# A ring of five stacked units, projections one step earlier, and weights loaded by stage

**Profile.** How to read it: one execution, slowest core, us unless ns; L and a number is a source line. 1 busy time by engine, 2 the same in 40 slices (tenths; PEclk the granted TensorE clock), 3 DMA queues, 4 the chain that set the end, 5 groups by cost and what they waited for, 6 DMA issues and landing times. The chain is left out here.

```text
span 1607.5 us, 28520 instructions
## 1 busy us (share of the span) xinstructions
PE 1297.7 (81%) x9212; PEld 1058.4 (66%) x9212; DVE 1032.0 (64%) x2837; ACT 795.2 (49%) x1946; POOL 591.6 (37%) x973
## 2 busy tenths in 40 slices
PE   1788978899499999999564788864916899779998
PEld 1677755799378888887343566643914777658887
DVE  3666745346487777778586678853335676478776
ACT  1244544110487777777351444542301454457886
POOL 5355650000254444444334010126055666632222
PEclk9998979799699999999786889986956999789999
DMA  6432300000730000000005323201113333022120
GB/s 209 54 47 44 41 2 1 1 1 1 244 98 5 4 5 4 1 2 1 0 1 136 47 46 46 41 11 42 35 35 50 51 51 44 2 54 61 52 60 14
DMA packets 63101, 66.14 MB, mean 41 GB/s; under 512 B 8219, under 2 KB 55260, under 8 KB 62316
## 3 DMA queue, kind: packets, MB, share of 16 engines
q1 hardware_dynamic: 61196, 60.71, 17.9%
q0 software_dynamic: 1760, 3.61, 1.0%
HBM read 31.42 MB, written 12.58 MB: 27 GB/s over the span
## 5 line engine op out<-in xcount | busy, mean ns | idle before, releaser
L2700 POOL TENSOR_SCALAR L_pn<-L_pn,L_rs 128x256 f32<-128x256 f32 x128 | 138.6, 1083 | 191.8 <-DVE L_rs L2722 189.1
L565 DVE TENSOR_REDUCE L_mx<-bank 128x2 f32<-128x384 f32 x256 | 138.9, 552 | 84.4 <-PE bank L322 83.1
L444 ACT ACTIVATE L_pt<-bank 128x384 f32<-128x384 f32 x256 | 124.7, 492 | 131.2 <-PE bank L333 123.4
L507 POOL TENSOR_SCALAR_AFFINE_SELECT L_pt<-L_pt 128x254 f32<-128x254 f32 x256 | 105.1, 411 | 133.7 <-ACT L_pt L444 132.2
L322 PE MATMUL bank<-L_k_stack,L_q_stack 128*128 128x192 f32 x512 | 138.4, 357 | 0.0
L2656 ACT ACTIVATE L_pn<-bank,L_nm 128x256 f32<-128x256 f32 x256 | 119.4, 474 | 23.3 <-DVE L_nm L2745 23.3
L312 PE MATMUL bank<-window_mask,identb 128*128 128x384 bf16 x256 | 92.0, 359 | 48.1 <-DMA L_k_stack<-L_parts 22.4
L2124 DVE TENSOR_TENSOR F_hl<-F_hs,F_hh 128x512 fp32r<-128x512 f32 x128 | 102.1, 823 | 36.1 <-ACT F_hh L2061 35.8
L333 PE MATMUL bank<-L_q_stack,L_k_stack 128*128 128x192 f32 x512 | 106.1, 294 | 6.0 <-DMA L_q_stack<-L_sh 5.6
L1084 DVE TENSOR_REDUCE L_mx<-bank 128x2 f32<-128x512 f32 x128 | 85.5, 681 | 35.2 <-PE bank L799 34.6
L513 POOL TENSOR_SCALAR_AFFINE_SELECT L_pt<-L_pt 128x254 f32<-128x254 f32 x256 | 105.0, 411 | 0.0
(11 more groups left out here) (453 smaller groups left out, 3657.9 us busy)
## 6 DMA issues: line engine op xcount, KB each, us to landing
L_q_stack<-L_parts SPq DMA_DIRECT2D x144, 64.0 KB
L_k_stack<-L_parts SPq DMA_DIRECT2D x144, 64.0 KB
expert_rows<-clear_row SPq DMA_DIRECT2D x8, 1024.0 KB, 10.5
F_gb<-gate_rows SPq DMA_DIRECT2D x32, 256.0 KB, 4.1
L_ct<-in_ctxT SPq DMA_DIRECT2D x32, 128.0 KB, 3.3
place_early<-in_F_W SPq DMA_DIRECT2D x2, 2048.0 KB, 10.7
place_middle<-in_F_W SPq DMA_DIRECT2D x2, 2048.0 KB, 14.1
place_early<-in_F_W SPq DMA_DIRECT2D x1, 1536.0 KB
```

Source lines behind the costliest of these rows:

```text
L444: act.activation(pt[:, n % PR, :, :], src, ACT.Exp, scale=scale).then_inc(p_ready, 1)
L507: g.affine_select(out=far, in_=far, compare_op=ALU.is_ge, fill=0.0, base=-1, pattern=[[WINDOW, TPB], [-1, P - 1]], channel_multiplier=1).t ...
L565: v.tensor_reduce(mx[:, u % 2, h, :], NPS[n % 2][:, 0:TPB * W].rearrange("p (t n) -> p t n", t=TPB), AX.X, ALU.max).then_inc(max_ready, 1)
L2700: g.tensor_scalar(pn[:, n % 4, 0, :], pn[:, n % 4, 0, :], rs[:, n % 4, 0:1], None, ALU.mult).then_inc(norm0_ready, 1)
```

**Old kernel.**

- median of three runs: 1613.3 us (1612.61 to 1616.3)
- profiled execution, its own time: 1609.27 us
- span of that execution in the trace: 1607.5 us
- PE busy: 1297.7 us (81% of the span)
- PEld busy: 1058.4 us (66%)
- DVE busy: 1032.0 us (64%)
- ACT busy: 795.2 us (49%)
- POOL busy: 591.6 us (37%)
- PE busy, 44 to 240 us (first attention): 163.61 us of 196, granted clock 0.88
- PE busy, 860 to 1052 us (rotary attention): 152.89 us of 192, granted clock 0.89
- PE busy, 1195 to 1380 us (last attention): 147.25 us of 185, granted clock 0.86

**Computes.**

```python
# layer 0: banded attention with projections; layer 3: the same without projections
q = heads(layernorm(x) @ Wq.T + bq)          # 16 heads of 8 features
k, v = heads(ctx @ Wk.T + bk), heads(ctx @ Wv.T + bv)
scores = q @ k.T / sqrt(8)
scores = where(abs(i - j) <= 64, scores, -inf)   # not in layer 2
x = x + tanh(g_xattn[L]) * (softmax(scores) @ v @ Wo.T + bo)
# layer 2: no band; k and v are turned by rotary positions after projection
x = x + tanh(g_ffn[L]) * ffn[L](layernorm(x))
# layer 0: 8 experts, each takes its top tokens; layer 1: cross attention of 16 heads of 64, ternary ffn
# layer 2: top-1 of 8 experts; layer 3: top-4 of 8 experts
```

**Change tried.** The ring has five slots. `parts` has two buffers, by sequence; the semaphore that counts a stack's loads is one for each slot. SyncE issues the shift rows first and then the stack of unit t+2. The projection of the second sequence stands ahead of the loop, the others in odd steps, one step earlier than before. Two of the K-stack memsets stand inside the first step. Weights are loaded in the stage before their use: the first block loads those of the first attention alone, and the large expert weights go out in chunks, two loads in a step, in the stage ahead of theirs. The expert weights of the last layer take the place of the third's, and are loaded during the last attention. The identity serves as the last attention's V weight, and the zero row serves in place of `clear_row`.

```diff
-RING = 4
+RING = 5
...
-        self.zrow = sb("zrow", [2, S])
+        self.zrow = sb("zrow", [P, S])
...
 def banded_attention(c, L, w, gate, next_loads):      # roped_attention in the same way
...
-        parts = sb("parts", [P, 4, S], F32R)
+        parts = sb("parts", [P, 2, 4, S], F32R)
...
-                                         src).then_inc(stacked[u % 2], 16)
+                                         src).then_inc(stacked[u % RING], 16)
...
                 for t in range(U + 2):
                     if t % 2 == 0 and t // 2 + 2 < B:
                         load_ctx(t // 2 + 2)
-                    if t >= 1 and t + 1 < U:
-                        stack(t + 1)
                     if t >= 1 and t - 1 < U:
                         shift(t - 1)
+                    if t + 2 < U:
+                        stack(t + 2)
+                    for s, dst, src in next_loads[2 * t:2 * t + 2]:
+                        sp.dma_start(dst, src).then_inc(s, 16)
...
                     need(pe, split_q, 4 * b)
-                    need(pe, sh_ready, 4 * (b - 1))
+                    need(pe, sh_ready, 4 * b - 6)
...
-                    if u % 2 == 0:
-                        pe.wait_ge(split_q, 4 * min(B, u // 2 + 2))
-                    else:
+                    if u == 0:
+                        pe.wait_ge(split_q, 8)
+                    elif u % 2 == 1:
+                        pe.wait_ge(split_q, 4 * min(B, (u + 3) // 2 + 1))
                         pe.wait_ge(va_ready, min(B, (u + 1) // 2 + 1))
...
                 project_qk(0)
                 project_v(0)
+                project_qk(1)
...
-                            if even and t // 2 + 1 < B:
-                                project_qk(t // 2 + 1)
+                            if not even and (t + 3) // 2 < B:
+                                project_qk((t + 3) // 2)
...
-                    if b >= 1:
-                        act.wait_ge(stacked[0], stack_loads(2 * b - 2))
-                        act.wait_ge(stacked[1], stack_loads(2 * b - 1))
+                    if b >= 2:
+                        for u in (2 * b - 4, 2 * b - 3):
+                            act.wait_ge(stacked[u % RING], stack_loads(u))
...
                 split_low(0)
+                v.memset(KS[:, 1].bitcast(F32), 1.0).then_inc(k_cleared, 1)
                 place_v(0)
-                for r in range(1, RING):
-                    v.memset(KS[:, r].bitcast(F32), 1.0).then_inc(k_cleared, 1)
+                split_low(1)
+                v.memset(KS[:, 2].bitcast(F32), 1.0).then_inc(k_cleared, 1)
...
                             maxima(t, h)
+                        if t == 0 and h in (3, 6):
+                            v.memset(KS[:, 2 + h // 3].bitcast(F32), 1.0).then_inc(k_cleared, 1)
...
-                        if h == 6 and even and t // 2 + 1 < B:
-                            split_low(t // 2 + 1)
+                        if h == 7 and not even and (t + 3) // 2 < B:
+                            split_low((t + 3) // 2)
...
 def roped_attention(c, L, w, gate, next_loads, w2, R, QS, KS):
...
-                    if t == 0:
-                        for s, dst, src in next_loads:
-                            sp.dma_start(dst, src).then_inc(s, 16)
...
 def program(nc, a, out):
...
-        at_start, after_experts0, after_ternary = [], [], []
+        at_start, in_band0, in_experts0, in_wide, in_roped, in_band3 = [], [], [], [], [], []
...
+        experts0 = Weights("experts0", in_band0)
+        experts0.load("W1", None, a["F0_W1"], first[:, 0:n], 3)
+        experts0.load("W2", None, a["F0_W2"], first[:, n:n + E * FT0 * D], 6)
...
-        att1 = Weights("att1")
+        att1 = Weights("att1", in_experts0)
...
-        att2 = Weights("att2")
+        att2 = Weights("att2", in_wide)
...
+        experts2.load("W1", None, a["F2_W1"], middle[:, 0:E * F], 8)
+        experts2.load("W2", None, a["F2_W2"], middle[:, E * F:2 * E * F], 8)
...
-        att3 = Weights("att3")
-        att3.load_all("L3_", square("WqT", "WvT", "WoT"))
+        att3 = Weights("att3", in_wide)
+        att3.load_all("L3_", square("WqT", "WoT"))
...
+        experts3 = Weights("experts3", in_band3)
+        experts3.load("W1", None, a["F3_W1"], last[:, 0:E * F], 8)
+        experts3.load("W2", None, a["F3_W2"], last[:, E * F:2 * E * F], 8)
```

More of the change, by code:

```diff
@@ L135, in _ @@
             def _(g):
-                g.memset(c.clear_row[:], 0.0)
                 g.memset(c.ones[:], 1.0).then_inc(const, 1)
@@ L206, in banded_attention @@
     SHIFT_ROW = 3 * DH
-    stack_loads = lambda u: 16 * (7 * (u // 2 + 1) - min(u // 2 + 1, RING // 2))
+    stack_loads = lambda u: 16 * sum(7 if n >= RING else 6 for n in range(u % RING, u + 1, RING))
     pre = f"L{L}_"
     sem = lambda n: c.sublayer_sem(pre + n)
-    (ct_in0, ct_in1, proj_q, proj_v, split_q, va_ready, stacked0, stacked1, n_ready, max_ready, shT_ready, sh_ready,
+    (ct_in0, ct_in1, proj_q, proj_v, split_q, va_ready, n_ready, max_ready, shT_ready, sh_ready,
      shifted, t_ready, p_ready, pv_ready, o_ready, trT_ready, rc_ready, cn_ready, cnT_ready, cnT_copied,
@@ L221, in banded_attention @@
             "gated_bias", "biased"))
-    ct_in, stacked = [ct_in0, ct_in1], [stacked0, stacked1]
+    ct_in, stacked = [ct_in0, ct_in1], [sem(f"stacked{r}") for r in range(RING)]
     with ExitStack() as own:
@@ L463, in _ @@
                     act.wait_ge(s, all_loads)
-                split_q_high(0)
-                split_k_high(0)
+                for b in range(2):
+                    split_q_high(b)
+                    split_k_high(b)
                 for t in range(U + 6):
@@ L481, in _ @@
                             exps(t - 2, h)
-                        if h == 5 and even and t // 2 + 1 < B:
-                            split_q_high(t // 2 + 1)
-                        if h == 6 and even and t // 2 + 1 < B:
-                            split_k_high(t // 2 + 1)
+                        if h == 5 and not even and (t + 3) // 2 < B:
+                            split_q_high((t + 3) // 2)
+                        if h == 6 and not even and (t + 3) // 2 < B:
+                            split_k_high((t + 3) // 2)
             @block.gpsimd
             def _(g):
+                g.memset(QS[:, 0].bitcast(F32), 0.0).then_inc(q_cleared, 1)
+                g.memset(QS[:, 1].bitcast(F32), 0.0).then_inc(q_cleared, 1)
+                g.memset(va[:], 1.0).then_inc(zeroed, 1)
+                for r in range(2, RING):
+                    g.memset(QS[:, r].bitcast(F32), 0.0).then_inc(q_cleared, 1)
                 c.clear_spent(g)
-                g.memset(QS[:, 0].bitcast(F32), 0.0).then_inc(q_cleared, 1)
-                g.memset(va[:], 1.0).then_inc(zeroed, 1)
-                for r in range(1, RING):
-                    g.memset(QS[:, r].bitcast(F32), 0.0).then_inc(q_cleared, 1)
                 for s, all_loads in w["loaded"]:
@@ L658, in __init__ @@
         self.ltri = at(P, next(part))
[L659 to L665, removed]
+        self.order8 = sb("route_order", [P, E])
+        self.region = sb("route_region", [P, E])
+        self.m1 = sb("route_max", [P, TPB])
+        self.tmp = sb("route_tmp", [P, TPB, E])
+        self.slotf = sb("route_slotf", [P, NT])
+        self.slot = sb("route_slot", [P, NT], I32)
+        self.total = sb("route_total", [P, E])
 def roped_attention(c, L, w, gate, next_loads, w2, R, QS, KS):
@@ L720, in roped_attention @@
         route_out = MISC[:, S:S + TPB * E].rearrange("p (t e) -> p t e", e=E)
-        w1h, w1l = (x[:, 0:2].rearrange("p r h n -> p (r h n)") for x in (QS, KS))
+        w1h, w1l = (x[:, 1:3].rearrange("p r h n -> p (r h n)") for x in (QS, KS))
         batch = lambda b: slice(TPB * b, TPB * (b + 1))
@@ L915, in _ @@
                             pv(t - 2, 0)
-                        if h == 5 and t % 2 == 0 and t // 2 + 1 < B:
-                            project_qk(t // 2 + 1)
+                        if h == 5 and t % 2 == 1 and (t + 3) // 2 < B:
+                            project_qk((t + 3) // 2)
                         if h == 6 and t % 2 == 0 and 0 <= b4 < B:
@@ L934, in split_q_high @@
                     act.wait_ge(proj_q, b + 1)
[L935 to L938, removed]
+                    if b >= 2:
+                        for u in (2 * b - 4, 2 * b - 3):
+                            act.wait_ge(stacked[u % RING], stack_loads(u))
+                    act.activation(parts[:, b % 2, 0, :], PA[:, 0:S], ACT.Identity, bias=w["bq"]).then_inc(split_q, 1)
                 def split_k_high(b):
                     act.wait_ge(kf_ready, b + 1)
-                    act.copy(parts[:, 2, :], kf[:, 0, :]).then_inc(split_q, 1)
+                    act.copy(parts[:, b % 2, 2, :], kf[:, 0, :]).then_inc(split_q, 1)
                 def exps(u, h):
@@ L986, in _ @@
                             copy_normed(b4)
[L987 to L990, removed]
+                        if h == 5 and t % 2 == 1 and (t + 3) // 2 < B:
```

(55 more changed lines are left out.)

90 lines of the change are left out of this document (41 added, 49 removed).

**Forecast.** TensorE, wherever its next stack has landed, was taken to pace the three stages that stack queries and keys. Start 11.5 + waits 27 + clock 4 - costs 6 = 36.5 us, so 1613.3 to about 1577 us, range 1559 to 1596.

**After the run.** Faster: a run takes 3.5% less time than it did.

The kernel took 1557.3 us (median of four runs, 1551.5 to 1565.25) against 1613.4 us before: a ratio of 0.9652, 95% interval 0.9608 to 0.9697. The profiled execution took 1565.25 us, with a span of 1563.5 us, and is the longest of the four; against the span before it is 44.0 us shorter. What follows accounts for those 44 us. Units are counted from the first; where they are called even or odd they are counted from 0, as in the code, so that the fifth and the seventh unit are even.

A forecast was written before the change was run, and what follows sets the result against it.

The forecast's parts named there:

- The start: Before the first attention: SyncE through with weight loads by about 7.4 us, so the stage begins some 11.5 us earlier.
- The clock: TensorE's clock no longer falls after a removed pause: perhaps 4 us more gained.
- Zeroing waits: TensorE's 19.1 us of waits for the zeroing row, last in a stack: four fifths, 15 us, counted as gained.
- The third unit's waits: Three stacking stages: waits of 3.33 us in the first, about as much in the last, 5.3 us in the rotary, should go.
- The two memsets: K-stack memsets between unit 0's maxima, 1.76 us each: cost about 2 us a stage net, within 6 us of costs.
- The first unit's waits: Longest waits, at each stacking stage's first unit, 7.8 us twice and 9.4 us: left whole.
- The denser odd steps: One PSUM bank carries maxima, V and next Q and K in odd steps: cost, with the memsets, 6 us together.
- One PSUM bank that carries maxima, V and the next Q and K in turn: Chain through it makes TensorE wait 3 us in 24 odd steps, 72 us, ending near 1643 us; slower: chance 0.04.

**Why the prediction was right in direction and too small.**

The forecast was 36.5 us, to 1577 us; the change brought 56.1 us by the medians, and 1557.3 us lies just below the range of 1559 to 1596. The four executions lie between 1551.5 and 1565.25 us, one of them inside the range, so by how little it was missed is partly luck. The main cause of the measured gain is twofold. Weights no longer issued in the first block let the first attention begin 12.2 us earlier, and in the two banded attentions stacks are issued early enough that TensorE hardly waits for them and seldom falls to half clock afterwards: these stages went from 196.0 to 178.3 and from 192.5 to 175.5 us.

In the two profiled executions, 44.0 us apart, the gain is made up of 12.2 us at the start; 19.0 us of waits in the banded stages that are gone; 13.2 us that remain between the fourth and the sixteenth unit of these stages, where the granted clock rose from 0.93 and 0.94 to 0.98 and 1.00; 2.5 us in the rest of them; and 1.4 us in the rotary attention. The other stages took 4.3 us longer, which nothing in the forecast stood for.

- **The start, forecast as 11.5 us: right.** The first matmul of the first attention moved from 31.30 to 19.07 us. With most weights put back into the first block, and nothing else, it stood at 30.42 us and the kernel took 1569.4 us, 12.1 us more than with the change.
- **The clock, forecast as 4 us: the step that failed.** That it falls after a pause was seen, its size was not: the forecast put perhaps 4 us on all pauses together. Some of the waits of 1 to 2 us that came back at every second unit were followed by half clock too. After a wait of 1.86 us the granted clock was 0.51 for 6.5 us, the lower level of 1.2 GHz. When the kernel before got 14 needless matmuls in the place of each such wait, its banded stages became 7.8 and 7.3 us shorter and the kernel 13 us faster (1597.2 against 1610.2 us), though each stack was issued as late before its use as it had been. That is 15.1 us where the sum had 4. The Trainium skill, page "TensorE: Matmul & The Clock Gate", section "Part 1: The HAM clock gate (the "warmup" mystery)", says that "the default state is throttled, and activity releases the throttle". The traces agree: with the pauses filled the middle of the first attention ran at a granted clock of 1.00, without at 0.93.
- **Zeroing waits, forecast to shrink by four fifths, 15 us: they went entirely.** These are TensorE's waits for the transfer that sets two rows of a used ring slot to zero again. All 20.6 us are gone, 19.0 of them in the banded stages. What came in their place there is small, 2.3 us more of waits for VectorE's maxima and 3.1 us for V.
- **The third unit's waits, forecast as 12 us in the three stages: gone, and about half of it was gained.** From the first to the fourth unit the stages took 27.1, 35.0 and 26.8 us and now take 26.3, 31.6 and 24.7 us, 6.3 us less. The two memsets that now stand between the first maxima (1.76 us each) make TensorE wait 1.68 us twice in each banded stage, and the start at half clock lasts longer: in the last attention the granted clock was 0.52 over the first 16.0 us of scores, where before it was 0.52 over the first 6.0 us. The forecast had set about 2 us a stage against that, so net it was near.
- **The first unit's waits, left whole by the forecast: right for the time.** They fell from 24.9 to 12.2 us over the three stages, but the projection of the second sequence now stands in them: from a stage's first matmul to its first scores it is 13.2, 15.2 and 13.0 us, where it was 13.1, 14.8 and 12.7.
- **The denser odd steps, in the forecast a part of 6 us of costs: in the profiled rotary stage they took nearly the whole gain.** Waits for key parts there fell by 11.7 us, waits for maxima rose by 14.0 us (5.2 to 19.2); with the projections put back into the even steps they were 5.3 us again. The profiled stage is 1.4 us shorter. That understates it, as far as the runs go: with early projections it took 251.3, 252.0, 252.4 and 245.9 us in four kernels, with late ones 252.7, 257.1, 257.1 and 257.7, means 5.7 us apart, and one of the 257.1 is the same code of this stage as the 252.7. How much it truly gained stays open.
- **One PSUM bank that carries maxima, V and the next Q and K in turn, named as the strongest way to a slower kernel (72 us): it did not bite.** TensorE's waits for V in the new place came to 1.6 and 1.5 us in the two banded attentions.

What the forecast did not see is that the fifth ring slot and the earlier projection are worth nothing without each other. With a ring of four and everything else changed, the kernel took 1602.1 us; with five slots and projections in the even steps, 1624.7 us; with both, 1557.3 us. In the kernel before, the seventh unit's slot came free at 90.51 us and its split was done at 91.59 us, so opening one gate left the other. Weights loaded beside the stage are not the reason: with none beside it, the first attention took 190.9 us with four slots, where SyncE waited 38.1 us for the slot, and 200.9 us with late projections, where it waited 48.8 us for the split, against 174.7 us with both edits. Why the last attention became longer than it had been (204.8 and 206.6 us against 192.5) with only one of the two was not settled.

One thing more stays open: the medians differ by 56.1 us, the two profiled executions by 44.0. The one before lay 4 us under its median, the one after 8 us above its own, at a granted clock of 0.894 against 0.899 to 0.905 in the other three, whose stages were not traced.

**What to carry to other kernels.**

A wait that recurs every other step costs more than its length when TensorE comes out of it at half clock: read the granted clock of the stretch behind it and add that to its price. Where a transfer is held by two conditions that come true close together (1.1 us apart here), price them as one change: here either without the other bought nothing. And write out the queue's order before and after: a loop whose lines were swapped may issue exactly what it issued.

**What the runs showed of the hardware.**

In the first attention of the kernel before, TensorE was busy for 109.0 of the 123.5 us between the fourth and the sixteenth unit, with a short wait at every second unit. Behind the wait of 1.86 us at the seventh unit its granted clock was 0.51 for 6.5 us. It was not so every time: the fifth unit's wait was longer (2.29 us), and its step took 9.1 us, while the seventh's took 12.1 us.

Small transfers behind bulk loads on the same queue came only a little later. With a ring of four, in the last attention, two shift-row transfers whose issue ended at 1241.65 us behind two 256 KB chunks released TensorE at 1248.08 us, 6.4 us later; at the other units that waited in that stage it was 4.4 to 5.9 us. In the first attention of the kernel before, with no such loads, it was 4.9 to 5.1 us at four units. So two chunks cost 0.99 us of issue and, as an estimate from these figures, at most some 1.5 us of landing, and the 12.6 us of such waits in that stage are not shown to come from them. In the changed kernel the same chunks stand in the same place and the waits are 1.9 us a stage.
